# A graph layer and a mixture of experts on one core: own slots for page pairs, block ends without GpSimd's drain, branch numbers read inside the blocks, expert weights loaded later

## The chip, the cores and the metric

The kernel runs on one core of a Trainium2 chip, as one launch. A time is the device's time for one execution, in microseconds (us). The core has five engines with a queue each: TensorE (PE, with PEld for its weight loads), VectorE (DVE), ScalarE (ACT), GpSimd (POOL) and SyncE (SP), which here only issues transfers. Transfers run on 16 DMA engines. A name with a q behind it (POOLq, SPq) is what an engine's queue does itself: branches, semaphore waits, drains, loads of a register, issues of transfers.

## The reference

```python
x = x + _L0_gnn_ref(_layernorm(x), src, dst, ...)     # x: 3125 x 256, float32; 50000 edges, sorted by dst
x = x + _L0_ffn_ref(_layernorm(x)[None], ...)[0]
# _L0_gnn_ref
neigh = segment_sum(node_feats[src], dst, num_segments=n)
h = (1.0 + eps) * node_feats + neigh
h = relu(h @ W1 + b1) @ W2 + b2                         # 256 -> 512 -> 256
h = (h - mean) * rsqrt(var + BN_EPS) * gamma + beta     # statistics over all nodes
# _L0_ffn_ref
idx = argmax(xf @ router_w.T + router_b)                # one of 32 experts for each node
h = relu(xf @ W1[idx] + b1[idx])                        # 256 -> 64
out = relu(h @ W2[idx] + b2[idx])                       # 64 -> 256
```

## The kernel before, in words

The work stands in three blocks, one after the other. A block gives each engine a list of its own; the engines meet at its end, in a barrier for which GpSimd's queue first executes a drain. After each block every engine loads one number into a register (`values_load`) and branches on it: if a check failed, a slow version of the stage runs again. With these inputs no branch goes that way.

**Aggregation (lines 409 to 694, to 244.4 us).** The nodes are cut into 8 groups of 400 columns. For each group VectorE writes one-hot matrices (`onehots`, L242), TensorE multiplies them into counts (`build`, L272), ScalarE copies those out (`keep`, L317), and TensorE multiplies the counts of the group before with the node features (`sums`, L281) into `h_ps`; VectorE adds the result to `hT` (`add`, L254), two groups behind. TensorE goes through `tensor_group(0)` to `tensor_group(8)`. Before the last one it sums how many edges were found (L549 to L552), VectorE copies the sum to `total` (L691), and the branch of L701 and L702 reads it. Meanwhile SyncE, ScalarE and GpSimd cut the expert weights into two float16 halves and store them in DRAM.

**MLP (lines 831 to 1020, to 319.6 us).** The same 8 groups. `up` and `down` (L857, L869) are TensorE's, each of 24 matmuls, in the order up(g + 1), down(g). ScalarE makes the ReLU and the high halves, VectorE the low halves (`low`, `low_hid`), `keep` (the bias, then the statistics of the batch norm) and, before the last group, `check_bounds` (L969): 11 small operations and two sums on bounds of h, of the weights and of the expert weights. TensorE adds the two sums over the partitions (L895) between `down(6)` and `down(7)`, and VectorE copies them to `overflow` and `unfit`. SyncE loads the halves of the expert weights into `ew16` from the block's start on (L834 to L850). The branch of L1023 and L1024 reads `overflow`.

**Router and experts (lines 1451 to 1836, to the end).** The batch norm, the second layer norm and the router run over five batches of five tiles of 128 tokens. VectorE computes for each token its row in a table `by_expert` in DRAM, in which every page of 128 rows belongs to one expert, and GpSimd scatters the rows there (`dispatch`, L1495). When all 25 tiles have landed, SyncE loads the first 40 pages, two at a time: `FastPages.load` (L1155). The 20 pairs go through a pipeline over the engines: ScalarE and VectorE normalise a page each (`normalise`), TensorE turns both (`turn`), ScalarE and VectorE take high and low halves (`high`, `low`), VectorE copies the weights of the pair's two experts (`fetch`), TensorE multiplies (`up`, `down`), ScalarE makes the ReLU into `og` (`relu`), VectorE adds the page itself (`add`), and GpSimd scatters the two pages to the output (`scatter`, L1170). `xg` has 6 slots for pairs, `og` has 4:

```python
for j in range(PAIRS):                                   # FastPages.load, PAIRS = 20
    if j >= XSLOTS:                                      # 6
        sp.wait_ge(self.s_out[(j - XSLOTS) % OSLOTS], 32 * ((j - XSLOTS) // OSLOTS + 1))
    sp.dma_start(self.xg[:, j % XSLOTS], pages_of[:, 2 * j:2 * j + 2, :])
```

The wait is there because a scatter reads its row numbers out of the slot. GpSimd's last wait (L1179) is for all stores. The block's end (its lines carry L1359) and the branch of L2048 and L2049 close the program.

## Time and profile before

| | us |
|---|---|
| median of 3 runs | 490.28 |
| the three runs | 489.07, 490.28, 494.17 |
| the profiled execution | 491.76 |
| its span, first to last instruction | 490.1 |

| engine | busy us | share of the span |
|---|---|---|
| TensorE | 360.4 | 74% |
| VectorE | 341.8 | 70% |
| ScalarE | 242.0 | 49% |
| GpSimd | 161.6 | 33% |

The span is 1.7 us shorter than the time of the execution; all stamps count from its start. The shares of busy time are means over stages with different limits. The three blocks end at 244.4, 319.6 and 485.3 us. The granted clock of TensorE was 0.905 of full speed over the span (full is 2.4 GHz; the lower level, 0.5, is 1.2).

### The profile page before, as it was taken

Reading aid. Unit: us, or ns where it says so; the run is one execution under the profiler, and the core shown is the slowest. Engines: PE = TensorE matmul, PEld = TensorE weight load, DVE = VectorE, ACT = ScalarE, POOL = GpSimd, SP = SyncE. Lnnn points to the kernel's source line nnn. Section 1 sums busy time; section 2 is a strip of 40 time slices with the busy share of each in tenths; the row PEclk is TensorE's granted clock in tenths of the full one; section 3 lists DMA queues with packets and bytes.
Section 4 is the critical chain, followed back from the end, with each engine's and each line's share of the span. In section 5 each row is a group of like instructions: output and inputs, shape, how many; then the busy total and the mean of one; then the engine's idle time right before and its main releaser. Section 6 shows DMA issues by size and latency. Waiting matters only on the chain. (4 is left out here: it accounts for less than half of the span.)

```text
span 490.1 us, 8504 instructions
## 1 busy us (share of the span) xinstructions
PE 360.4 (74%) x2621; PEld 234.3 (48%) x2621; DVE 341.8 (70%) x765; ACT 242.0 (49%) x461; POOL 161.6 (33%) x165
## 2 busy tenths in 40 slices
PE   0026978999979999999869999837876137796650
PEld 0004555666646666665435555424443126575430
DVE  4799896769968999952048777676887526686640
ACT  1146774667555766652047574339543025455430
POOL 6740160007372839200000000020366705555560
PEclk9999997999989999999979999978888559878975
DMA  6850000699943231100089920000012242444410
GB/s 229 243 16 0 1 1 1 182 287 223 87 150 110 69 104 45 48 3 0 1 162 190 187 30 0 0 4 0 24 66 77 97 135 66 151 154 130 149 78 15
DMA packets 54596, 43.06 MB, mean 88 GB/s; under 512 B 24581, under 2 KB 48763, under 8 KB 54552
## 3 DMA queue, kind: packets, MB, share of 16 engines
q1 hardware_dynamic: 50600, 32.35, 31.0%
q0 software_dynamic: 3952, 10.17, 5.8%
q8 instruction: 22, 0.36, 0.4%
q14 instruction: 22, 0.18, 0.1%
HBM read 19.74 MB, written 20.14 MB: 81 GB/s over the span
## 5 line engine op out<-in xcount | busy, mean ns | idle before, releaser
L284 PE MATMUL h_ps<-at,xhl 128*128 (+1 forms) x800 | 151.4, 339 | 0.1
L323 ACT ACTIVATE at<-build_ps 128x500 f32 (+1 forms) x160 | 103.1, 728 | 58.0 <-PE build_ps L277 57.6
L284 PEld LDWEIGHTS h_ps<-at,xhl 128*128 (+1 forms) x800 | 76.7, 100 | 50.5 <-issue 5.1
L247 DVE TENSOR_TENSOR zoh<-iota,z 128x1008 f16<-128x1008 f16 x80 | 63.5, 794 | 28.1 <-PE build_ps L277 27.8
L247 DVE TENSOR_TENSOR soh<-iota,slo 128x1024 f16<-128x1024 f16 x80 | 74.7, 933 | 0.0
L277 PE MATMUL build_ps<-zoh,soh 128*128 128x126 f16 x640 | 54.4, 232 | 16.4 <-DVE soh L247 12.1
L277 PEld LDWEIGHTS build_ps<-zoh,soh 128*128 128x128 f16 x640 | 44.9, 104 | 30.9 <-DVE soh L247 11.3
L1174 POOL DMA_INDIRECT out_dram<-og,xg x40 | 41.9, 1049 | 43.4 <-DVE og L1328 36.1
L518 POOL TENSOR_SCALAR xs<-xs 128x1024 f32<-128x1024 f32 (+2 forms) x10 | 25.6, 2564 | 60.1 <-ACT xs L594 59.7
L864 PE MATMUL up_ps<-hs,w1s 128*128 128x400 f16 x192 | 35.6, 346 | 6.7 <-DVE hs L945 6.7
L1164 POOL MEMSET four<- 128x128 f16 x1 | 0.2, 204 | 113.2 <-POOLq L805 113.2
L1246 ACT ACTIVATE xn<-xg 128x256 f32<-128x256 f32 x20 | 12.0, 598 | 49.8 <-DMA xg<-by_expert 49.8
L1191 PE MATMUL x_ps<-ident,xn 128*128 128x128 f32 x80 | 16.4, 341 | 26.4 <-ACT xn L1246 26.3
L877 PE MATMUL down_ps<-hids,w2s 128*128 128x400 f16 x192 | 33.8, 333 | 0.0
L918 ACT ACTIVATE hid<-up_ps,b 128x400 f32<-128x400 f32 x32 | 19.0, 593 | 22.6 <-PE up_ps L864 22.6
L864 PEld LDWEIGHTS up_ps<-hs,w1s 128*128 128x128 f16 x192 | 19.4, 101 | 22.0 <-DVE hs L945 7.1
L1500 POOL DMA_INDIRECT by_expert<-xs,row x25 | 24.9, 998 | 8.9 <-issue 6.4
L1191 PEld LDWEIGHTS x_ps<-ident,xn 128*128 128x128 f32 x80 | 12.6, 212 | 30.1 <-ACT xn L1246 17.5
L505 POOL TENSOR_TENSOR xhl<-xs,xhl 128x1280 f16<-128x1280 f32 x5 | 14.4, 2884 | 35.2 <-ACT xhl L569 35.2
L1304 DVE TENSOR_SCALAR xn<-xg 128x256 f32<-128x256 f32 x20 | 8.3, 413 | 25.1 <-DMA xg<-by_expert 25.0
L877 PEld LDWEIGHTS down_ps<-hids,w2s 128*128 128x128 f16 x192 | 18.7, 98 | 13.6
L180 PE MATMUL h_ps<-ident,rowsf 128*128 128x128 f32 x10 | 3.4, 444 | 28.9 <-ACT rowsf L560 28.9
(217 smaller groups left out, 605.0 us busy)
## 6 DMA issues: line engine op xcount, KB each, us to landing
by_expert<-xs SPq DMA_DIRECT2D x1, 7224.0 KB, 35.3
xg<-by_expert SPq DMA_DIRECT2D x20, 259.0 KB, 3.1
xs<-in_L_ffn_W_dram SPq DMA_DIRECT2D x8, 512.0 KB, 4.2
halves<-xs SPq DMA_DIRECT2D x16, 256.0 KB, 3.1
xt<-in_x_dram SPq DMA_DIRECT2D x4, 640.0 KB, 5.2
ew<-halves SPq DMA_DIRECT2D x2, 1024.0 KB, 15.4
ew<-xs SPq DMA_DIRECT2D x1, 2048.0 KB, 20.2
w<-in_L_gnn_W_dram SPq DMA_DIRECT2D x2, 512.0 KB, 7.7
```

What stands on the lines that cost most here:

```text
L247: dve.tensor_tensor(to[:, u].rearrange("p b (i two) -> p b i two", two=2), iota16[:, 0:n].rearrange("p (i two) -> p i two", two=2).unsquee ...
L277: last = pe_.matmul(self.build_ps[:, u, b // QUAD, (b % QUAD) * ZP:(b % QUAD + 1) * ZP], self.soh[:, u, b, :], self.zoh[:, u, b, :], start ...
L284: last = pe_.matmul(self.h_ps[:, g % 2, k, 0:GN], xhl[:, bass.ds(t, 1), part, k * P:(k + 1) * P].rearrange("p a b -> p (a b)"), self.at[:, ...
L323: act_.activation(to.rearrange("p t (b r) -> p b t r", r=W), fr.rearrange("p b (t r) -> p b t r", r=W), ACT.Copy).then_inc(self.s_at, 1)
L505: pool_.tensor_tensor(xhl[:, t:t + n, 1, :], xs[:, t:t + n, 0:D], xhl[:, t:t + n, 0, :], ALU.subtract).then_inc(s_lo, 1)
L518: link(pool_.tensor_scalar(of, of, EWS, None, ALU.mult))
L864: last = pe_.matmul(up_ps[:, m, 0:GN], w1s[:, a, k, m * P:(m + 1) * P], hs[:, u, b, k, :], start=(k == 0 and i == 0), stop=(k == KD - 1 an ...
L877: last = pe_.matmul(down_ps[:, u, f, 0:GN], w2s[:, a, m, f * P:(f + 1) * P], hids[:, u, b, m, :], start=(m == 0 and i == 0), stop=(m == KH ...
L918: act_.activation(hid[:, u, m, :], up_ps[:, m, 0:GN], ACT.Relu, bias=b1[:, m:m + 1], scale=1.0 / (WSCALE * HSCALE), accum_out=hidsum[:, ba ...
L1174: pool_.indirect_dma_start(out, bass.IndirectOffsetOnAxis(ap=self.xg[:, j % XSLOTS, i, ID:DW].bitcast(I32), axis=0), self.og[:, j % OSLOTS ...
L1191: last = pe_.transpose(self.t_ps[:, j % 2, (i * KD + k) * P:(i * KD + k + 1) * P], self.xn[:, j % 2, i, :].rearrange("p (d k) -> p k d", k ...
L1500: pool_.indirect_dma_start(by_expert, bass.IndirectOffsetOnAxis(ap=row[0:n, t:t + 1], axis=0), xs[0:n, t, :], None).then_inc(s_disp, 16)
```

## The change

- `xg` is no longer a tile of 6 slots. Each of the 20 pairs has its own place: 12 in the tile `xs` and 8 in the tile `yT`. A load now waits for the load six pairs before it; six semaphores are used in turn, as before.
- Every block is made with `no_gpsimd_drain=True`. The barrier at its end stays.
- The number on which each branch decides is loaded by each engine at the end of its own list within the block, behind a wait for the number, and the branch (`If_ne`, `If_cmp`) compares that register. The range checks that `values_load` made on SyncE's queue go with it.
- The number of edges found is summed in group 4, after TensorE's first pair of steps (`COUNT_IN`, `sum_found`), into a column of `h_ps` that the groups leave free. VectorE copies it out at the end of its group 4, and TensorE waits for that before group 5.
- `check_bounds` is parted: the bounds of the weights are checked early in the MLP (`check_weights`), those of h and of the hidden values after the statistics of group 6. TensorE runs `down(7)` before the sum. VectorE copies the sum after the last two `keep_down` operations and before the last statistics.
- SyncE issues the loads of the expert weights when the first part of `up(0)` is done (`s_up`), not at the start of the block.

```diff
--- before.py
+++ after.py
@@ -117,6 +117,11 @@
+    ENG = mybir.EngineType
+    edges_seen = nc.alloc_registers("edges_seen")
+    breaches = nc.alloc_registers("breaches")
+    pages_used = nc.alloc_registers("pages_used")
...
@@ -308,8 +313,10 @@
-            def tensor_group(self, pe, g, split_ready=None):
+            def tensor_group(self, pe, g, split_ready=None, after_first=None):
                 self.pair(pe, g, 0, True, False, split_ready)
+                if after_first is not None:
+                    after_first()
...
@@ -406,9 +413,10 @@
-            block = ctx.enter_context(nc.Block())
+            block = ctx.enter_context(nc.Block(no_gpsimd_drain=True))
+            COUNT_IN = 4
...
@@ -518,6 +528,8 @@
+                pool.wait_ge(s_totalled, 1)
+                pool.reg_load(edges_seen[ENG.Pool], total[0:1, 0:1])
...
@@ -543,13 +555,19 @@
+                def sum_found():
+                    pe.wait_ge(s_found, 1)
+                    pe.wait_ge(one.s_h, KD * (COUNT_IN - 1))
+                    pe_.matmul(one.h_ps[0:1, COUNT_IN % 2, 0, 511:512], foundp[:], ones32[:], start=True, stop=True,
+                               skip_group_check=True).then_inc(s_sum, 1)
+
                 for g in range(2, GROUPS):
-                    one.tensor_group(pe, g)
-
-                pe.wait_ge(s_found, 1)
-                pe.wait_ge(one.s_at, 2 * STEPS * GROUPS)
-                pe_.matmul(one.build_ps[0:1, 0, 0, 0:1], foundp[:], ones32[:], start=True, stop=True)\
-                   .then_inc(s_sum, 1)
+                    if g == COUNT_IN + 1:
+                        pe.wait_ge(s_totalled, 1)
+                    one.tensor_group(pe, g, None, sum_found if g == COUNT_IN else None)
+
+                pe.wait_ge(s_totalled, 1)
+                pe.reg_load(edges_seen[ENG.PE], total[0:1, 0:1])
                 one.tensor_group(pe, GROUPS)
 
             @block.scalar
...
@@ -687,8 +707,11 @@
-                vec.wait_ge(s_sum, 1)
-                dve.tensor_copy(total[:], one.build_ps[0:1, 0, 0, 0:1]).then_inc(s_totalled, 1)
+                    if g == COUNT_IN:
+                        vec.wait_ge(s_sum, 1)
+                        dve.tensor_copy(total[:], one.h_ps[0:1, COUNT_IN % 2, 0, 511:512]).then_inc(s_totalled, 1)
+                vec.wait_ge(s_totalled, 1)
+                vec.reg_load(edges_seen[ENG.DVE], total[0:1, 0:1])
                 one.add(vec, GROUPS - 2)
...
-        everything = nc.values_load(total[0:1, 0:1], min_val=0, max_val=E)
-        with nc.If(everything != E):
+        with nc.If_ne(edges_seen, E):
             nc.all_engine_barrier()
...
             s_fetched = sem("expert_halves_in", ctx)
-            block = ctx.enter_context(nc.Block())
+            block = ctx.enter_context(nc.Block(no_gpsimd_drain=True))
 
...
+                sp.wait_ge(s_up, 1)
                 for h, (up_at, down_at) in enumerate(((UHI, DHI), (ULO, DLO))):
                     sp.dma_start(ew16[:, :, up_at:up_at + KD * EH],
...
@@ -848,6 +872,13 @@
                     sp.dma_start(ew16[EH + h:EH + h + 1, :, UB:UB + EH],
                                  halvesb1[h].rearrange("(a e n) -> a e n", a=1, e=NE)).then_inc(s_fetched, 16)
                 sp.wait_ge(s_fetched, 16 * 8)
+                sp.wait_ge(s_breaches, 1)
+                sp.reg_load(breaches[ENG.SP], overflow[0:1, 0:1])
+
+            @block.gpsimd
+            def _(pool):
+                pool.wait_ge(s_breaches, 1)
...
@@ -891,9 +922,11 @@
                 down(GROUPS - 2, 0, True)
+                down(GROUPS - 1, 1, True)
                 pe.wait_ge(s_broken, 2)
                 pe_.matmul(up_ps[0:1, 0, 0:2], ones32[:], brokenp[:], start=True, stop=True).then_inc(s_over, 1)
-                down(GROUPS - 1, 1, True)
+                pe.wait_ge(s_breaches, 1)
+                pe.reg_load(breaches[ENG.PE], overflow[0:1, 0:1])
 
...
@@ -955,45 +990,59 @@
-                def keep(g, u, n):
+                def keep_down(g, u):
                     for f in range(KD):
                         vec.wait_ge(s_down, g * KD + f + 1)
                         dve.tensor_scalar(yT[:, f, bass.ds(g * GN, GN)], down_ps[:, u, f, 0:GN],
                                           1.0 / (WSCALE * HSCALE), b2[:, f:f + 1], ALU.mult,
                                           ALU.add).then_inc(s_kept, 1)
+
+                def keep_stats(g, n):
                     for f in range(KD):
                         vec.wait_ge(s_kept, g * KD + f + 1)
...
+                both = hst[:].rearrange("p a (h s) -> p a h s", s=3)
+                bothw = wst[:].rearrange("p a (h s) -> p a h s", s=3)
+
+                def compare(cases):
+                    for i, (v, bound, n) in cases:
                         to = breaks[:, 0:n[0] * (n[1] if len(n) > 1 else 1)]
                         if len(n) > 1:
                             to = to.rearrange("p (a b) -> p a b", b=n[1])
                         link(dve.tensor_scalar(to, v, bound, 0.0, ALU.is_ge, ALU.add,
                                                accum_out=broken[:, i:i + 1]))
+
+                def check_weights():
+
+                    link(dve.tensor_tensor(squares[:, NH:NH + 4, :], bothw[:, :, :, 1], bothw[:, :, :, 1],
+                                           ALU.mult))
+                    compare((
+                        (2, (squares[:, NH:NH + 4, :], W_BOUND ** 2, (4, 2))),
+                        (3, (bothw[:, :, :, 2], W_BOUND ** 2, (4, 2))),
+                        (5, (ewsq[:, 0:GCH], EW1_SQUARES, (GCH,))),
+                        (6, (ewsq[:, GCH:2 * GCH], EW2_SQUARES, (GCH,))),
+                        (7, (ewsq[:, 2 * GCH:2 * GCH + 1], EB1_SQUARES, (1,))),
+                        (8, (ewsq[:, 2 * GCH + 1:2 * GCH + 2], EW2_SQUARES, (1,))),
+                    ))
+                    dve.tensor_reduce(brokenp[:, 1:2], broken[:, 5:9], AX.X, ALU.add).then_inc(s_broken, 1)
+
+                def check_bounds():
+
+                    vec.wait_ge(s_relu, GROUPS * KH)
+                    link(dve.tensor_tensor(squares[:, 0:NH, :], both[:, :, :, 1], both[:, :, :, 1], ALU.mult))
+                    compare((
+                        (0, (squares[:, 0:NH, :], H_BOUND ** 2, (NH, 2))),
+                        (1, (both[:, :, :, 2], H_BOUND ** 2, (NH, 2))),
+                        (4, (hidsum[:], 2 * H_BOUND, (GROUPS * KH,))),
+                    ))
                     dve.tensor_reduce(brokenp[:, 0:1], broken[:, 0:5], AX.X, ALU.add).then_inc(s_broken, 1)
-                    dve.tensor_reduce(brokenp[:, 1:2], broken[:, 5:9], AX.X, ALU.add).then_inc(s_broken, 1)
 
                 low(0, 0)
                 low(1, 1)
@@ -1002,6 +1051,7 @@
+                check_weights()
...
@@ -1012,16 +1062,19 @@
                 low_hid(GROUPS - 2, 0)
                 keep(GROUPS - 3, 1, GN)
                 low_hid(GROUPS - 1, 1)
+                keep(GROUPS - 2, 0, GN)
+                vec.wait_ge(s_stat, KD * (2 * GROUPS - 1))
                 check_bounds()
-                keep(GROUPS - 2, 0, GN)
+                keep_down(GROUPS - 1, 1)
                 vec.wait_ge(s_over, 1)
-                dve.tensor_copy(overflow[:], up_ps[0:1, 0, 0:1])
+                dve.tensor_copy(overflow[:], up_ps[0:1, 0, 0:1]).then_inc(s_breaches, 1)
                 dve.tensor_scalar(unfit[:], up_ps[0:1, 0, 1:2], float(BAD), None, ALU.mult)
-                keep(GROUPS - 1, 1, N - (GROUPS - 1) * GN)
-
-
-        breaches = nc.values_load(overflow[0:1, 0:1], min_val=0, max_val=P * 5 * GROUPS * KH)
-        with nc.If(breaches != 0):
+                keep_stats(GROUPS - 1, N - (GROUPS - 1) * GN)
+                vec.wait_ge(s_breaches, 1)
+                vec.reg_load(breaches[ENG.DVE], overflow[0:1, 0:1])
+
+
+        with nc.If_ne(breaches, 0):
...
@@ -1118,7 +1171,7 @@
-        XSLOTS = 6
+        LOADS = 6
...
-                self.xg = sb("xg", [P, XSLOTS, 2, DW], F32, ctx)
+                room = [v.rearrange("p (j i d) -> p j i d", i=2, d=DW)
+                        for v in (xs[:].rearrange("p t d -> p (t d)")[:, 0:T // 2 * 2 * DW],
+                                  yT[:].rearrange("p k n -> p (k n)")[:, 0:KD * NP // (2 * DW) * 2 * DW])]
+                self.xg = [room[0][:, j] for j in range(T // 2)] + [room[1][:, j] for j in range(PAIRS - T // 2)]
...
@@ -1155,10 +1211,9 @@
                 for j in range(PAIRS):
-                    if j >= XSLOTS:
-                        sp.wait_ge(self.s_out[(j - XSLOTS) % OSLOTS], 32 * ((j - XSLOTS) // OSLOTS + 1))
-                    sp.dma_start(self.xg[:, j % XSLOTS], pages_of[:, 2 * j:2 * j + 2, :])\
-                      .then_inc(self.s_in[j % XSLOTS], 16)
+                    if j >= LOADS:
+                        sp.wait_ge(self.s_in[j % LOADS], 16 * (j // LOADS))
+                    sp.dma_start(self.xg[j], pages_of[:, 2 * j:2 * j + 2, :]).then_inc(self.s_in[j % LOADS], 16)
 
...
@@ -1508,6 +1566,8 @@
+                pool.wait_ge(s_pages, 1)
+                pool.reg_load(pages_used[ENG.Pool], page_total[0:1, 0:1])
...
@@ -1831,9 +1895,11 @@
                 dve.tensor_copy(expert[:], expert_ps).then_inc(s_number, 1)
-                dve.tensor_tensor(page_total[:], total_ps, unfit[:], ALU.add)
+                dve.tensor_tensor(page_total[:], total_ps, unfit[:], ALU.add).then_inc(s_pages, 1)
                 vec.wait_ge(s_number, 1)
                 fast.combine(vec)
+                vec.wait_ge(s_pages, 1)
+                vec.reg_load(pages_used[ENG.DVE], page_total[0:1, 0:1])
 
...
-        pages_used = nc.values_load(page_total[0:1, 0:1], min_val=0, max_val=CHUNKS + BAD * (2 * GCH + 2) * P)
-        with nc.If(pages_used > FIRST):
+        with nc.If_cmp(pages_used, FIRST, "IS_GT"):
             nc.all_engine_barrier()
             with ExitStack() as ctx:
                 run_pages(0, CHUNKS, "_again", ctx)
```

The parts left out do the same for the other engines' register loads, for the other blocks, and for the other uses of `self.xg[j]`.

## Rows read from the trace of the kernel before

**Rows 1.** The chain that ended last, shares of the span by line (page).

```profile
DMA xg<-by_expert 4%; DMA out_dram<-og,xg 4%; PE x_ps L1534 2%; PE l_ps L1544 1%; POOL out_dram L1174 1%; PE y_ps L1523 1%; DMA by_expert<-xs,row 1%; PE x_ps L1191 1%; DVE og L1328 1%; POOL by_expert L1500 1%; DVE st L1718 1%; ACT xt L1659 1%; PE l_ps L1207 1%; ACT yT L1648 1%; ACT lT L1677 0%
```

**Rows 2.** Waits of the page stage by engine, then SyncE's queue: total, times, longest.

```profile
ACT xn L1246 <- DMA xg<-by_expert: 49.8, 13, 23.3
...
SPq L1160 <- DMA out_dram<-og,xg: 56.2, 14, 12.7
```

**Rows 3.** The same chain in order of time: start, us, what.

```profile
409.71 3.05 DMA out_dram<-og,xg
```

**Rows 4.** VectorE in the page stage: start, us, line, operation, out<-in.

```profile
409.67 0.67 DVE L1328 TENSOR_TENSOR og<-og,xg 128x512 f32<-128x512 f32 x1
410.27 0.40 DVE L1304 TENSOR_SCALAR xn<-xg 128x256 f32<-128x256 f32 x1
410.59 0.64 DVE L1296 COPY wc<-ew 128x832 f16 x2
...
412.10 0.67 DVE L1328 TENSOR_TENSOR og<-og,xg 128x512 f32<-128x512 f32 x1
```

**Rows 5.** GpSimd: start, us, what [idle before]; then its scatters: busy us, mean ns.

```profile
408.20 1.20 POOL L1174 DMA_INDIRECT out_dram<-og,xg  x1 [15.38 <-DVE og L1328]
409.71 1.65 POOL L1174 DMA_INDIRECT out_dram<-og,xg  x1 [0.30 <-issue]
411.67 1.94 POOL L1174 DMA_INDIRECT out_dram<-og,xg  x1 [0.30 <-issue]
...
448.92 1.45 POOL L1174 DMA_INDIRECT out_dram<-og,xg  x1 [0.80 <-DVE og L1328]
...
477.21 0.96 POOL L1174 DMA_INDIRECT out_dram<-og,xg  x1 [0.30 <-DMA out_dram<-og,xg]
...
L1174 POOL DMA_INDIRECT out_dram<-og,xg x40 | 41.9, 1049 | 43.4 <-DVE og L1328 36.1 <-issue 7.0 <-DMA out_dram<-og,xg 0.3
```

**Rows 6.** Busy us (x) of PE, PEld, DVE, ACT, POOL; clock, DMA share, GB/s.

```profile
402.00:403.00 1.00, 1.00 (x8) 0.61 (x6) 0.68 (x2) 1.00 (x3) 0.00 (x0) 0.50 1.02 354
```

**Rows 7.** GpSimd's queue: ns min/median/max, first to last start.

```profile
L1359 POOLq DRAIN  x1: 5374/5374/5374, 479.9 to 479.9; - x1
...
L1179 POOLq EVENT_SEMAPHORE  x2: 17/30/43, 477.1 to 479.6; - x2
...
L334 POOLq DRAIN  x1: 1667/1667/1667, 206.8 to 206.8; - x1
```

**Rows 8.** The load of the page count on GpSimd's queue.

```profile
L2048 POOLq TENSOR_LOAD <-page_total x1: 302/302/302, 485.4 to 485.4; - x1
```

**Rows 9.** After the aggregation: ScalarE's load, TensorE's branch, ScalarE's first work.

```profile
L701 ACTq TENSOR_LOAD <-total x1: 480/480/480, 244.6 to 244.6; - x1
...
L833 PEldq COMPARE_BRANCH  x1: 4068/4068/4068, 245.3 to 245.3; - x1
...
247.94 1.63 ACT L903 ACTIVATE hs<-hT 128x800 f16<-128x800 f32 x2 [22.07 <-issue]
```

**Rows 10.** The end of the MLP and VectorE's load behind it.

```profile
311.06 0.20 DVE L976 TENSOR_TENSOR squares<-hst 128x32 f32<-128x32 f32 x1
...
313.67 0.19 PE L895 MATMUL up_ps<-brokenp,ones 128*1 128x2 f32 x2 [0.71 <-DVE brokenp L996]
313.80 4.23 PE L877 MATMUL down_ps<-hids,w2s 128*128 128x400 f16 x24
...
318.07 0.63 DVE L961 TENSOR_SCALAR yT<-down_ps,b 128x400 f32<-128x400 f32 x1 [1.40 <-PE down_ps L877]
...
L1023 DVEq TENSOR_LOAD <-overflow x1: 324/324/324, 319.8 to 319.8; - x1
```

**Rows 11.** TensorE at a lower clock: two turns, and their stretch.

```profile
428.73 1.13 PE L1191 MATMUL x_ps<-ident,xn 128*128 128x128 f32 x4 [2.62 <-ACT xn L1246]
...
432.68 1.06 PE L1191 MATMUL x_ps<-ident,xn 128*128 128x128 f32 x4
...
430.00:435.00 5.00, 5.00 (x38) 4.19 (x36) 4.39 (x11) 2.92 (x6) 2.40 (x3) 0.51 0.41 132
```

67 lines of the change are left out of this document (33 added, 34 removed).

## The prediction

> **What bounds the kernel now.** The chain of waits that ended last comes first. Its largest shares are two transfers of the page stage, the load of a pair of pages and the scatter of its output [rows 1]. The waits, by engine, say who stands behind them: ScalarE's normalise waits 49.8 us for the load (23.3 of them for the first, which nothing here moves), and SyncE's queue, which issues the load, waits 56.2 us in 14 pieces for the scatter of an older pair [rows 2]. The same chain in order of time shows the loop: a scatter that holds the chain for 3.05 us to its landing, after which the next load is issued [rows 3]. So a pair starts when a slot of xg comes free, and that takes the whole way through the pipeline. Between the first scatter (408.20) and the last landed one (479.6) lie 71.4 us, for 20 pairs.
>
> How fast are the engines when the loads are there? That is the first stretch, for which six slots were filled at once. VectorE adds pair after pair 2.43 us apart (409.67 to 412.10) [rows 4]. A scatter on GpSimd takes 0.96 us at its shortest and 0.30 us passes before the next, so a pair of them takes 2.52 us [rows 5]. GpSimd is the slower of the two by a little, and its first three scatters took 1.20, 1.65 and 1.94 us.
>
> **Part 1, a slot for every pair.** The wait of SyncE on the scatter goes; a load waits only for the load six before it. 20 loads of 265 KB at the 354 GB/s of the stretch in which the first six were under way [rows 6] are 15 us, done by about 413, when three or four of 40 scatters are out. The loads are then no bound. What is late next is GpSimd's queue. Its first scatter stays at 408.20, since everything before it is as it was. The sum: three scatters as they are (4.79 us), 37 at a length that I have to choose, 39 gaps of 0.30 us (11.7), and 1.42 us from the last scatter's end (478.17) to the landed store (479.6) [rows 5, 7].
>
> The length is the one unknown of weight. Bound below: 0.96, that of the last one, which had VectorE idle beside it. Bound above: 1.60, the mean of the first three, the only ones that ran wholly beside a busy VectorE. The mean over all 40 is 1.05 [rows 5]. I take 1.08, near to that mean, for this reason: GpSimd is the slower engine, so the four og slots fill, and VectorE is then paced by it. An og slot is free 1.42 us after a pair's second scatter, the ReLU (0.6) and the add (0.67) follow, and the normalise and the two copies come 2.7 us after that scatter: just where the first scatter of the next pair but one begins. That costs it about 0.25 us, a pair 2.8 us. So 4.79 + 40.0 + 11.7 = 56.5; 408.20 + 56.5 + 1.4 = 466.1 in place of 479.6: **13.5 us less**. With 0.96 it is 18.0 less, with 1.60 for all 40 (64.0 + 11.7, to 485.3) 5.7 more.
>
> A rule of the Trainium skill speaks against the change ("SBUF — State Buffer", section "Who interferes with whom"): it says that VectorE's copies and tensor_scalars, in their two-port modes, lock GpSimd out of a port that it shares with it, and by the same page it writes the descriptors of its transfers through that port. By that rule, the trace agrees in part: the scatter at 409.71 ran beside the add and the copy at 410.59, and took 1.65 us; but the one at 411.67 met no copy in its time and took 1.94 [rows 4, 5].
>
> TensorE needs no price of its own at full clock: its work for a pair lies inside VectorE's 2.43 us in that stretch. The move of xg into xs and yT changes no instruction: both were last read before the dispatch landed, which SyncE awaits. The four og slots are kept, and their turn (0.6 + 0.67 + 0.3 + 2.5 + 1.4 = 5.5 us for a pair, against 4 x 2.8) does not bind; even a landing of 4.6 us, three more, would be covered.
>
> **Part 2, blocks closed without GpSimd's drain.** At the end of the program the drain on GpSimd's queue takes 5.374 us, after all stores have landed, and all five engines wait for it [rows 7]. It goes: **5.4 us less**. The block ends before save nothing by this: GpSimd's drain of the aggregation was over at 208.5, 36 us before that block's end [rows 7], and in the MLP it has no work. The bound on the other side is zero, if whatever GpSimd finishes in that time is waited for by the end of the program instead.
>
> **Part 3, branch numbers read inside the blocks.** Each block end was followed by a load of one number on every engine, 0.30 us at the last branch, 0.48 (ScalarE) at the first, 0.32 (VectorE) at the second [rows 8, 9, 10]. They now run in the queues before the barrier, while VectorE's last operations execute. ScalarE's first operation of the MLP, at 247.94, follows its load by 2.8 us, in which the trace shows no wait, and I count that as staying. TensorE's branch ends at 249.4 and its first matmul waits until 249.89 for hs: 0.5 us of room, the same as what is saved, if the branch itself also starts earlier [rows 9]. So 0.5, 0.3 and 0.3: **1.1 us less**.
>
> The edge count moves from the end of the aggregation into group 4: one matmul of the kind of that at 313.67, 0.19 us [rows 10], on TensorE, which is the bound there, and as much less before the last group, where it stood. Nil, and 0.2 us either way. The new wait of TensorE before group 5 has VectorE's copy in front of it, and that copy stands ahead of the one-hots that group 5 needs anyway: at most 0.15 us.
>
> **Part 4, the end of the MLP.** TensorE's last 24 matmuls began at 313.80, because the count of breaches stood before them: VectorE's checks (from 311.06 on) and the sum at 313.67, for which TensorE had waited 0.71 us. Without it they begin at 312.96: 0.84 us. Given back: the copy of the sums (about 0.2 us) now stands between VectorE's last keep and the last statistics. The checks of the h statistics, five operations of 0.2 us, lie where VectorE waited 1.40 us for the last matmuls. **0.65 us less** [rows 10]. The weight checks, 8 operations of about 0.2 us, go to the start of the MLP, beside TensorE, whose matmuls fill that stage and find their operands ready. If that cover were gone they would cost 1.6 us.
>
> **Part 5, expert weights later.** The four large loads start 6 us later, at the first finished up product (252), and end at about 296 for 290. Their first reader is the page stage. Nil; if they shared something with the fetch of code at 245 to 249, a few tenths more are gained, under the 0.5 us of TensorE's room.
>
> **The sum.** The profiled execution took 491.76 us, 1.5 more than the median of 490.28. 491.76 - 13.5 - 5.4 - 1.1 - 0.65 = 471.1; measured from the median it would be 469.6. I forecast 470.5.
>
> **Rivals.**
> 1. Scatters stay long beside a dense VectorE. For: the first three. Against: of the 37 after them the longest took 1.45 (448.92). With a mean of 1.33 for the 37, between 1.05 and 1.60, the stage ends at 475.3, and the time is 480.3; with 1.60 for all it is 490.3. If the normalise and the two copies of each pair held GpSimd up for their whole length, a pair would cost 2.52 + 0.40 + 0.64 = 3.56 us, and the time would be 485.5. Chance of the three together 0.17. (The last of them is the rule of the Trainium skill, "SBUF — State Buffer", taken whole.)
> 2. The drain's 5.4 us are only moved: 476.5. For: nothing in the trace says what GpSimd does in it. Against: all its semaphores had been met. 0.13.
> 3. TensorE stays at 1.2 GHz. At a granted clock of 0.51 a pair takes it 3.95 us (428.73 to 432.68) [rows 11]. 19 pairs of that from the first add's end (407.93) end at 483.0, the stores at 486.9: 7.3 more, in all 491.9. For: that stretch follows a gap of 2.6 us on TensorE. Against: such gaps come from the loads, and after them pairs come without one. 0.06.
> 4. The side of slower: every scatter as long as the second and third, 1.80 us on average: 72.0 + 11.7 from 408.20, landed at 493.3, 13.7 more, in all 498.3. It decides from a mean of 1.64 us, where it has eaten the 7.15 us that the other parts bring. 0.03.
> 5. The loads still come one by one, because something other than the slot paces them: only the 7.15 us are gained, 484.6. Against: DMA moved 354 GB/s with the first six in flight [rows 6]. 0.04.
>
> The forecast has 0.57, by itself 464 to 475. The range for 8 in 10 is 463 to 483: a mean of 0.96 gives 466.6, or 465.1 by the median, and 2 us are for what I priced at nothing; above 483 lie the far part of rival 1, and rivals 3 to 5. A change of 1% (4.9 us) is about what a measurement tells from none. Faster by more: the forecast, rivals 2 and 5, most of rival 1, 0.88. Within it: the rest of rival 1 and rival 3, 0.09. Slower: 0.03.
>
> **What would show it.** In the changed kernel's trace the 20 loads should land by about 414, SyncE's wait for the scatter be gone, and GpSimd be busy from 407 on with gaps of 0.30 us only; its mean scatter is the number to read. If instead it waits for VectorE, and VectorE for TensorE, rival 3 holds. No drain of several us may stand on GpSimd's queue after the last scatter, and from the landed store to the end there should be 4.8 us in place of 10.5. From VectorE's last add of the aggregation to ScalarE's first copy 3.1 us should pass, not 3.6. The forecast is wrong if the mean scatter is over 1.3 us, or if the loads are spread over the stage.

## The result, and the profile after

The changed kernel takes 474.75 us (median of four runs, 473.44 to 478.43) against 492.23 for the kernel before in the same comparison: a ratio of 0.966, 95% interval 0.958 to 0.975. In a second comparison it took 472.24 against 488.11, 0.967 (0.963 to 0.970). The forecast was 470.5. The profiled execution has a span of 476.6 us for 490.1.

The chain that ended last, by line, of the changed kernel (it answers to [rows 1]):

```profile
POOL out_dram L1229 4%; PE l_ps L1604 2%; DMA out_dram<-og,yT 2%; DMA by_expert<-xs,row 1%; DMA out_dram<-og,xs 1%; PE x_ps L1594 1%; DVE st L1782 1%; PE y_ps L1583 1%; DVE xs L1787 1%; DVE og L1383 1%; POOL by_expert L1558 1%; ACT lT L1739 1%; DVE wc L1351 1%; ACT og L1322 1%; PE x_ps L1246 1%
```

The load of a pair has gone from it, and GpSimd's scatter (L1229) has come to the top. The kernel's waits in the page stage (waiter, whom it waited for, total us, times, longest):

```profile
ACT xn L1301 <- DMA xs<-by_expert: 23.3, 2, 23.2
POOL out_dram L1229 <- DVE og L1383: 18.5, 8, 16.3
...
ACT og L1322 <- DMA out_dram<-og,xs: 10.1, 10, 1.6
```

Of the 49.8 us in [rows 2] the 23.3 of the first load are left, which nothing in the change moves, and SyncE's 56.2 us for the scatter are not in the list any more. ScalarE's ReLU waits for an output slot instead: the four slots are full, and GpSimd sets the pace. All 20 loads are issued within 14.4 us, a new one as soon as the sixth before it has landed (ns min/median/max, first to last start), and the transfers run at 362 GB/s (busy us of PE, PEld, DVE, ACT, POOL; clock, DMA share, GB/s):

```profile
L1216 SPq DMA_DIRECT2D xs<-by_expert x12: 368/438/471, 401.1 to 408.4; - x12
L1216 SPq DMA_DIRECT2D yT<-by_expert x8: 368/368/1180, 409.2 to 415.5; - x8
```

```profile
412.00:413.00 1.00, 1.00 (x16) 0.90 (x16) 0.73 (x2) 1.00 (x3) 0.00 (x0) 1.00 1.09 362
```

GpSimd, answering to [rows 5], in order of time and then by group:

```profile
413.24 1.20 POOL L1229 DMA_INDIRECT out_dram<-og,xs  x1 [16.35 <-DVE og L1383]
414.74 1.66 POOL L1229 DMA_INDIRECT out_dram<-og,xs  x1 [0.30 <-issue]
416.70 2.83 POOL L1229 DMA_INDIRECT out_dram<-og,xs  x1 [0.30 <-issue]
419.84 2.12 POOL L1229 DMA_INDIRECT out_dram<-og,xs  x1 [0.31 <-issue]
...
469.44 0.96 POOL L1229 DMA_INDIRECT out_dram<-og,yT  x1 [0.30 <-DMA out_dram<-og,yT]
```

```profile
L1229 POOL DMA_INDIRECT out_dram<-og,xs x24 | 29.8, 1241 | 23.4 <-DVE og L1383 17.9 <-issue 5.5
L1229 POOL DMA_INDIRECT out_dram<-og,yT x16 | 15.5, 968 | 4.9 <-issue 4.0 <-DVE og L1383 0.6 <-DMA out_dram<-og,yT 0.3
```

All 39 gaps are 0.30 or 0.31 us. The first scatter comes 5.0 us later than in [rows 5], the third takes 2.83 us and the next two 2.12 each. VectorE beside them, which answers to [rows 4]:

```profile
417.13 0.67 DVE L1383 TENSOR_TENSOR og<-og,xs 128x512 f32<-128x512 f32 x1
417.73 0.40 DVE L1359 TENSOR_SCALAR xn<-xs 128x256 f32<-128x256 f32 x1
418.06 0.64 DVE L1351 COPY wc<-ew 128x832 f16 x2
418.62 0.67 DVE L1366 SCALAR_TENSOR_TENSOR xlo<-x_ps,xhi 128x512 f16<-128x512 f32 x1
419.23 0.40 DVE L1375 SCALAR_TENSOR_TENSOR hlo<-l_ps,hhi 64x256 f16<-64x256 f32 x1
419.56 0.67 DVE L1383 TENSOR_TENSOR og<-og,xs 128x512 f32<-128x512 f32 x1
...
421.98 0.67 DVE L1383 TENSOR_TENSOR og<-og,xs 128x512 f32<-128x512 f32 x1
```

Here VectorE has no gap, and the first two of the three long scatters end just where it begins an add: 416.70 + 2.83 = 419.53 at the add of 419.56, 419.84 + 2.12 = 421.96 at that of 421.98. In this stretch one scatter passes for each pair of VectorE's.

The end, on GpSimd's queue, answering to [rows 7]; then TensorE's last branch:

```profile
L1234 POOLq EVENT_SEMAPHORE  x2: 17/30/43, 469.3 to 471.9; - x2
```

```profile
L1414 POOLq EVENT_SEMAPHORE  x2: 17/17/17, 472.1 to 472.2; - x2
```

```profile
bacc.py:44 PEldq COMPARE_BRANCH  x1: 4237/4237/4237, 472.4 to 472.4; - x1
```

From the landed stores (471.9) to the barrier 0.3 us pass, with no drain. All but 0.5 us of the 4.7 that are left to the end are TensorE's branch past the code for the case that pages overflow.

### The profile page after: what moved, and what is told of

It is laid out like the page before. It is cut to its first block and busy times, and to the rows that moved or that the text cites. A ratio compares the mean times of both kernels' runs of the same rounds, so it can differ in the third digit from the quotient of the medians.

```text
span 476.6 us, 8506 instructions
## 1 busy us (share of the span) xinstructions
PE 358.9 (75%) x2621; PEld 230.9 (48%) x2621; DVE 338.7 (71%) x765; ACT 242.3 (51%) x461; POOL 164.5 (35%) x165
## 5 line engine op out<-in xcount | busy, mean ns | idle before, releaser
L282 PE MATMUL build_ps<-zoh,soh 128*128 128x126 f16 x640 | 55.1, 234 | 17.8 <-DVE soh L252 12.3
L1229 POOL DMA_INDIRECT out_dram<-og,xs x24 | 29.8, 1241 | 23.4 <-DVE og L1383 17.9
L515 POOL TENSOR_TENSOR xhl<-xs,xhl 128x1280 f16<-128x1280 f32 x5 | 14.4, 2889 | 34.7 <-ACT xhl L587 34.7
L1246 PE MATMUL x_ps<-ident,xn 128*128 128x128 f32 x80 | 15.1, 319 | 14.2 <-ACT xn L1301 13.1
L989 DVE SCALAR_TENSOR_TENSOR hids<-hid,hids 128x400 f16<-128x400 f32 x32 | 17.4, 570 | 9.8 <-ACT hids L946 9.7
L263 DVE SCALAR_TENSOR_TENSOR hT<-h_ps,hT 128x400 f32<-128x400 f32 x16 | 8.4, 569 | 19.6 <-PE h_ps L289 19.2
L1322 ACT ACTIVATE og<-y_ps 128x512 f32<-128x512 f32 x20 | 11.9, 597 | 16.9 <-DMA out_dram<-og,xs 10.1
```

Of the source, the lines that this page charges most:

```text
L282: last = pe_.matmul(self.build_ps[:, u, b // QUAD, (b % QUAD) * ZP:(b % QUAD + 1) * ZP], self.soh[:, u, b, :], self.zoh[:, u, b, :], start ...
L989: dve.scalar_tensor_tensor(out=hids[:, u, 1, m, :], in0=hid[:, u, m, :], scalar=HSCALE, in1=hids[:, u, 0, m, :], op0=ALU.mult, op1=ALU.sub ...
L1229: pool_.indirect_dma_start(out, bass.IndirectOffsetOnAxis(ap=self.xg[j][:, i, ID:DW].bitcast(I32), axis=0), self.og[:, j % OSLOTS, i, :], ...
L1246: last = pe_.transpose(self.t_ps[:, j % 2, (i * KD + k) * P:(i * KD + k + 1) * P], self.xn[:, j % 2, i, :].rearrange("p (d k) -> p k d", k ...
```

## The experiments

These are the kernels by stage, each from its own profile, in us: the start of VectorE's last add of the aggregation; from there to the start of the last dispatch scatter; to the first output scatter; to the end of the last; to the end of the span.

| kernel | last add | to last dispatch | to first scatter | to last scatter's end | to the end |
|---|---|---|---|---|---|
| before | 243.26 | 148.00 | 16.94 | 69.97 | 11.9 |
| no_drain | 237.84 | 151.71 | 18.02 | 68.83 | 6.5 |
| own_slots | 240.44 | 149.85 | 17.90 | 56.81 | 11.9 |
| both_big | 238.83 | 150.04 | 17.81 | 57.81 | 6.7 |
| changed | 245.58 | 149.74 | 17.92 | 57.16 | 6.2 |
| changed, again | 239.79 | 150.26 | 17.88 | 56.45 | 6.3 |
| warm | 239.96 | 150.03 | 16.09 | 58.80 | 2.3 |
| pad_end | 237.03 | 149.48 | 17.94 | 56.70 | 2.4 |

**The parts alone.** own_slots is the kernel before with the new `xg` and `load` and nothing else. no_drain is the kernel before with

```diff
-            block = ctx.enter_context(nc.Block())
+            block = ctx.enter_context(nc.Block(no_gpsimd_drain=True))
```

at all nine blocks, and both_big has both.

> The kernel before with the own slots alone (part 1). Theory A, the parts add up: the stage from the first scatter to the landed stores takes 58.7 us as in the changed kernel, in place of 71.4, so 490.3 - 12.7 = 477.6 us. The rival, that the drain at the end overlaps part of what the slots gain (GpSimd's last scatters are denser, so that its drain finds more to do): the drain takes over 6 us and the time is above 479. The 5.0 us by which the changed kernel's first scatter came later (413.24 against 408.20): if they are arrival times that differ from run to run, this kernel shows a first scatter anywhere between 407 and 414; if a small part of the change caused them, it is at 408.

Measured: 477.58 us, ratio 0.976 (0.972 to 0.980). The stage shrinks to 56.8 us, and the drain at the end takes what it took in [rows 7]:

```profile
L1361 POOLq DRAIN  x1: 5374/5374/5374, 466.7 to 466.7; - x1
```

Theory A holds, and the drain is no longer for denser scatters: 5374 ns in both. That the time itself, 477.58, meets the forecast 477.6 is luck in part: the kernel before took 488.11 in this comparison and not 490.3, so that the slots brought 10.5 us by the medians (11.8 by the ratio, with 1.9 either way) for the 12.7 forecast.

> The kernel before with the blocks closed without GpSimd's drain alone (part 2). Theory A, the drain does work that nobody waits for: 5.4 us less, 484.9 us, and 4.8 to 5.2 us from the landed store to the end. The rival, that the time only moves (rival 2 of the prediction): 490 us, with a wait of some 5 us elsewhere at the end.

Measured: 482.03, ratio 0.987 (0.984 to 0.990), 6.1 us less, with 1.7 either way. The tail is 5.4 us shorter (6.5 for 11.9), and no wait has taken the drain's place. Rival 2 of the prediction is refuted.

> Parts 1 and 2 together, without the reads inside the blocks, the count in group 4, the reordered end of the MLP and the later expert weights. Theory A, these small parts are worth 1 to 1.8 us together: 472.2 us by the stages, and about 1.5 above the changed kernel of the same comparison. Rival B, the small parts delay the stages ahead of the page stage by the 5 us seen: first scatter at 408, and this kernel 3 us or more faster than the changed one.

> The changed kernel once more, beside the other three on one chip. Theory A: 473 to 475 us, and its first scatter within 3 us of that of the kernel with parts 1 and 2 alone, with pauses of TensorE in the aggregation at 138 to 142 us that differ in length from run to run. Rival B: the first scatter again at 413, and at 408 in the one with parts 1 and 2 alone.

Measured: 471.55, ratio 0.966 (0.963 to 0.969), and 472.24, ratio 0.967 (0.963 to 0.970). The changed kernel's first scatter is at 407.93 this time and the other's at 406.68, so rival B falls: between the two profiles of one and the same kernel it moved by 5.3 us, all of it ahead of the last add of the aggregation (245.58 and 239.79). Theory A's 1 to 1.8 us for the small parts do not show either. The comparison of the two kernels is good to 2 us or so, and so can't exclude them; the traces say more, below.

Where the aggregation differs, the profiles show. In the aggregation ScalarE waits for loads of expert weights, and TensorE stops behind it. First the kernel before, then the changed one (in the table, 243.26 and 245.58):

```profile
ACT xs L594 <- DMA xs<-in_L_ffn_W_dram: 3.4, 2, 2.1
```

```profile
141.03 0.78 PE L277 MATMUL build_ps<-zoh,soh 128*128 128x126 f16 x8 [2.71 <-ACT at L323]
```

```profile
ACT xs L612 <- DMA xs<-in_L_ffn_W_dram: 4.8, 2, 3.4
```

```profile
142.00 1.02 PE L282 MATMUL build_ps<-zoh,soh 128*128 128x126 f16 x8 [4.00 <-ACT at L330]
```

ScalarE's longest wait for a load is 1.3 us longer and TensorE's stop 1.3 us longer, and after the stop TensorE is at the lower clock: the eight matmuls take 1.02 us for 0.78, and the granted clock is 0.50 from 142 to 146 in the changed kernel, from 142 to 144 in the one before. In the no_drain profile the pauses there are 0.83 and 0.16 us, the clock stays at 1.00, and its last add is 5.4 us earlier than in the kernel before. In the second profile of the changed kernel ScalarE waits 0.5 us in all for these loads, TensorE doesn't stop there, and the last add is 5.8 us earlier than in the first.

**Why scatters 3 to 5 are long.** Each of these kernels is the changed one with one thing turned. og8 is

```diff
-        OSLOTS = SLOTS // 2
+        OSLOTS = 8
...
                     pool.wait_ge(self.s_sum, j + 1)
+                    if j >= 4:
+                        pool.wait_ge(self.s_out[(j - 4) % OSLOTS], 32 * ((j - 4) // OSLOTS + 1))
```

> The changed kernel with eight output slots in place of four; each scatter also waits for the scatter of the pair four before it, as the four slots made it do before. Theory D: in the page stage a scatter takes 2.1 to 2.8 us while VectorE has no gap (scatters 3, 4 and 5 of the changed kernel), and 0.96 us once VectorE has to wait for an output slot. With twice the slots VectorE (2.43 us a pair) runs dense until eight pairs are made that are not out (its 16th pair, GpSimd's 8th), so 14 to 16 scatters are long instead of 3: 11 x 1.16 = 12.8 us more, some 485 us, slower than with four slots. Rival L: the long scatters come from the burst of page loads (until 6 us after the first scatter): still three long ones, 472 us. Rival N: nothing binds the first scatters but their own work, and more slots change nothing or gain up to 1 us.

Measured: 484.07 us, ratio 0.980 (0.973 to 0.987), against 0.967 with four slots. GpSimd in that profile, from the third scatter on (the ten from 417.58 to 439.41 all take 2.12):

```profile
414.44 2.83 POOL L1231 DMA_INDIRECT out_dram<-og,xs  x1 [0.30 <-issue]
417.58 2.12 POOL L1231 DMA_INDIRECT out_dram<-og,xs  x1 [0.30 <-issue]
...
439.41 2.12 POOL L1231 DMA_INDIRECT out_dram<-og,xs  x1 [0.30 <-issue]
441.83 1.41 POOL L1231 DMA_INDIRECT out_dram<-og,xs  x1 [0.31 <-issue]
443.55 0.96 POOL L1231 DMA_INDIRECT out_dram<-og,xs  x1 [0.30 <-issue]
```

More buffers made it slower, as theory D said: 11 scatters over 2 us in place of 3, for some 15 forecast, and a stage of 66.5 us for 56.5. They go on for 20 us after the last load has landed (418.5), so rival L is out.

og3 has `OSLOTS = 3` and nothing else.

> The changed kernel with three output slots. Theory D: VectorE has to wait for a slot a pair earlier, so one or two of the three long scatters become short: 1.2 to 2.3 us less, 470 to 471 us; a slot's turn is 0.60 + 0.67 + 2.52 + 2.5 = 6.3 us against three pairs of 2.53 = 7.6, which does not bind. Rival L (loads): 472 us, the same three long ones. If the turn binds after all, GpSimd's gaps exceed 0.30 us and the time is above 473.

Measured: 472.30, ratio 0.956 (0.949 to 0.963). The two scatters of 2.12 are gone, as theory D said, but four later ones are 1.4 to 1.7, and the stage is 56.95 us: no gain there. The ratio is below the 0.967 of four slots, and the intervals touch only at the edge; but the two are from different comparisons. og3's own time is the changed kernel's (472.30 and 472.24), and it is the kernel before that took 494.34 us here for 488.11 there. The trace shows nothing that a gain could come from.

loads2 has `LOADS = 2`.

> The changed kernel with two page loads under way at a time instead of six, so that they are spread over some 50 us. Theory D: the long scatters are unchanged as long as the loads feed VectorE (2.4 us a pair): 472 us. Rival L: with a third of the transfers under way the scatters 3 to 5 are shorter than 1.5 us, 468 to 469 us. In both, if a pair's load comes later than every 2.53 us, the stage is paced by it and the time rises.

Measured: 476.65, ratio 0.964 (0.957 to 0.972). Scatters 3 to 5 are 2.83, 2.12 and 2.12 again. The stage is 2.7 us longer than in the second profile of the changed kernel (59.15 for 56.45), with three more long ones at scatters 14 to 16 (1.57, 2.12, 1.58). Rival L is refuted.

tiny_fetch, in `fetch`:

```diff
-                    dve.tensor_copy(self.wc[:, j % WSLOTS, i, :],
-                                    ew16[:, bass.ds(e, 1), :].rearrange("p a n -> p (a n)")).then_inc(self.s_wc, 1)
+                    w = FWC if j < WSLOTS else 2
+                    dve.tensor_copy(self.wc[:, j % WSLOTS, i, 0:w],
+                                    ew16[:, bass.ds(e, 1), 0:w].rearrange("p a n -> p (a n)")).then_inc(self.s_wc, 1)
```

> The changed kernel with VectorE's copies of expert weights cut to two columns from the fifth pair on, so that the later pairs are multiplied by the weights of earlier ones: VectorE has 0.6 us less to do in a pair. If those copies (by theory P they hold up GpSimd's scatters, as the Trainium skill's page on the SBUF has it of VectorE's copies) are the cause, no scatter is over 1.5 us: 5 us less, 467 us. By theory D, in which it is the lack of a gap and not the kind of operation, the scatters get short only so far as gaps of VectorE appear: with TensorE at 2.1 us a pair they appear at once, so this run tells P and D apart only if long scatters remain. Rival L: three long scatters as before, 472 us.

Measured: 469.66, ratio 0.949 (0.940 to 0.958). No scatter is over 1.56 us and the stage is 53.2 us, 3.3 less, not 5. VectorE's work does it; which of its operations, this run can't say. stt_fetch is to say it:

```diff
-                    dve.tensor_copy(self.wc[:, j % WSLOTS, i, :],
-                                    ew16[:, bass.ds(e, 1), :].rearrange("p a n -> p (a n)")).then_inc(self.s_wc, 1)
+                    w = ew16[:, bass.ds(e, 1), :].rearrange("p a n -> p (a n)")
+                    dve.scalar_tensor_tensor(out=self.wc[:, j % WSLOTS, i, :], in0=w, scalar=1.0, in1=w,
+                                             op0=ALU.mult, op1=ALU.max).then_inc(self.s_wc, 1)
```

> The changed kernel with the copies of expert weights (two of 128x832 in 0.65 us, 40 in all) made by a scalar_tensor_tensor of the tile with itself, which gives the same values in an operation of another kind; by the other scalar_tensor_tensors' 0.68 us for 512 columns it takes about 1.0 us each, so that VectorE needs some 3.8 us for a pair and never has a gap. Theory D, any dense VectorE holds up GpSimd to one scatter for each pair of VectorE's: scatters of 3 to 3.5 us recur through the whole stage. Theory P, only operations of the copies' kind do: no scatter over 1.7 us; the stage is then VectorE's, 20 x 3.8 = 76 us, and the time 490 us under P and over 500 under D.

Measured: 490.03, ratio 1.007 (1.003 to 1.010). GpSimd:

```profile
409.05 2.79 POOL L1229 DMA_INDIRECT out_dram<-og,xs  x1 [16.28 <-DVE og L1384]
412.14 3.91 POOL L1229 DMA_INDIRECT out_dram<-og,xs  x1 [0.30 <-issue]
416.36 3.10 POOL L1229 DMA_INDIRECT out_dram<-og,xs  x1 [0.30 <-DVE og L1384]
...
424.84 1.86 POOL L1229 DMA_INDIRECT out_dram<-og,xs  x1 [0.30 <-issue]
427.01 1.25 POOL L1229 DMA_INDIRECT out_dram<-og,xs  x1 [0.30 <-issue]
```

Neither theory holds whole. The time and the stage are those of P (490 us, and 74.9 for its 76): VectorE has no gap in the 62 us from the first scatter on and needs 3.72 us for a pair. But P's limit of 1.7 us for a scatter is broken: without any copy the first three are longer than ever. One operation of the copies' kind is left for each pair, the normalise of 0.40 us, and that is no room for 3.91. D is wrong in saying that one scatter passes for each pair: from the fifth to the 29th they come as 1.86 and 1.25 by turns, two in VectorE's 3.72 us (the 30th takes 3.15).

Nor is this run a clean test of the kind of operation: the copy reads one tile from the SBUF, its substitute reads that tile twice, so that a second input came in with the new kind. And the lack of a gap alone isn't enough to make scatters long. In the changed kernel itself VectorE has no gap from 438.85 to 448.87, and the seven scatters that begin in that time take 0.96 to 1.57 us. What happens there is seen at VectorE's copies:

```profile
441.95 0.97 POOL L1229 DMA_INDIRECT out_dram<-og,xs  x1 [0.30 <-issue]
```

```profile
442.32 0.77 DVE L1351 COPY wc<-ew 128x832 f16 x2
```

The two copies take 0.77 us here for the 0.64 beside the long scatters: the first takes 0.36 as ever, the second 0.48, and it ends at 443.09, 0.17 us behind the scatter's end. All four of this kernel's copies over 0.44 us (the longest takes 0.60) end 0.17 or 0.18 us behind a scatter's end. So the delay goes both ways. Either the scatter is drawn out over VectorE's work, or it goes through in about 0.96 us and a copy is late. VectorE's scalar_tensor_tensors are never drawn out (0.67 to 0.69 us for 512 columns in all fourteen profiles).

What is left is weaker than either theory: a scatter that meets a VectorE without gaps can take two to four times its 0.96 us, and by how much depends on how the two fall together. What decides between a long scatter and a late copy stays open.

prefetch has `WSLOTS = 10`, and in `combine`:

```diff
+                for j in range(EARLY):
+                    if j % 2 == 0:
+                        es_ = experts_of(2 * j)
+                    for i in range(2):
+                        fetch(es_[(2 * j + i) % 4], j, i)
...
+                    f = j + EARLY - 4
+                    if EARLY <= f < PAIRS:
...
+                            fetch(es_[(2 * f + i) % 4], f, i)
```

with `EARLY` 10 as well.

> The changed kernel with ten slots of expert weights in place of four; VectorE copies those of the first ten pairs while it waits for the first page (388 to 398), and none in the four pairs that it makes first, so that it has no copy to do beside scatters 1 to 8. If the copies are what makes scatters 3 to 5 long: those take under 1.5 us, 3 us less, as in the kernel with the copies cut, 469 us. If the long ones only move to the stretch in which copies begin again, 472 us. Rival: VectorE starts the first page late because of the copies (20 x 0.33 = 6.5 us in 10 us), first scatter more than 18.3 us behind the last dispatch.

Measured: 470.72, ratio 0.965 (0.959 to 0.970). Scatters 1 to 9 are 0.96 to 1.43 us. VectorE copies again from 414.55 on; its first two pairs of copies are late (0.77 and 0.80 us), and then three scatters in a row, from 420.87 on, are 1.98, 2.83 and 2.12. The stage is 56.8 us. They were put off, not taken away, and they end where VectorE has its next gap (2.7 us, at 428.5).

**The clock and the last branch.**

warm is the changed kernel with three groups of matmuls whose result nobody reads, of 6, 18 and 40 (here the last two):

```diff
+                def warm(n):
+                    for _ in range(n):
+                        pe_.matmul(y_ps[:, 0, 0:GN], ew16[:, 0, 0:P], ew16[:, 0, 0:GN], start=True, stop=True,
+                                   skip_group_check=True)
+
+                warm(18)
                 pe.wait_ge(s_c, 11)
...
+                warm(40)
                 fast.multiply(pe)
```

> The changed kernel with matmuls whose result nobody reads, in three places where TensorE stood idle before work at 1.2 GHz: 6 at the end of the MLP, 18 before the router's first transposes, 40 before the first page. Theory W, the time between the end of the MLP and the first scatter depends on the clock that TensorE has after its pauses (from the first transpose of the router to the last dispatch it took 67.0 to 70.8 us in six profiles): the transposes that took 4.88 us at a granted 0.50 take 2.5 to 3.5, the router 66 us or less; the first scatter comes 16 us behind the last dispatch in place of 17.9; 4 to 5 us less, 468 us. Rival V, VectorE and ScalarE bound both stretches: within 1 us of the changed kernel, 472.

Measured: 468.29, ratio 0.962 (0.956 to 0.968). The way to the first scatter is 1.8 us shorter (16.09), TensorE's clock being 1.00 from 392 on. The router is no shorter (69.97 us from its first transpose to the last dispatch, for 69.9): its clock falls in the next pause, at 326.8, comes back at 333.7 and falls again at 344. And the stage is 2.3 us longer: another scatter of 2.83 us appears, the eighth, in a second stretch of 7.4 us in which VectorE has no gap. Theory W fails as a sum. The gain that there is stands at the very end:

```profile
bacc.py:44 PEldq COMPARE_BRANCH  x1: 335/335/335, 466.9 to 466.9; - x1
```

That branch took 4.1 to 4.4 us in the twelve profiles of the kernels above. pad_end asks whether the place of the branch in TensorE's program makes the difference:

> The changed kernel with 64 matmuls of one column behind TensorE's last one of the page stage; nobody reads their result, and they run where TensorE is done and GpSimd still scatters. In twelve of thirteen profiles TensorE's last branch takes 4.1 to 4.4 us and is the end of the program; in the one of the kernel with 64 matmuls more in other places it took 0.34 us. Theory Q, what counts is where the branch and its target lie in TensorE's program, and 64 instructions' room moves them: the branch takes under 0.5 us here too, 3.9 us less than the changed kernel, a ratio of 0.959 to the kernel before. Rival X, it was the other clock or the other timing of that kernel, or chance: 4.2 us again, ratio 0.967.

```diff
                     down(j)
+                for _ in range(64):
+                    pe_.matmul(self.t_ps[0:1, 0, 0:1], self.four[:, 0:1], self.four[:, 0:1], start=True, stop=True)
```

Measured: 468.63, ratio 0.963 (0.959 to 0.968).

```profile
bacc.py:44 PEldq COMPARE_BRANCH  x1: 422/422/422, 463.2 to 463.2; - x1
```

The trace says Q: 0.42 us, and the tail is 2.4 us for 6.2. The time is between the two forecasts and its interval holds both, so by the runs alone the gain isn't settled. A third case of the kind was in the change itself. TensorE's branch behind the MLP took 3.3 to 3.9 us in the four kernels without the small parts, and 0.34 or 0.43 in the ten with them. First the kernel before, then the changed one:

```profile
L1453 PEldq COMPARE_BRANCH  x1: 3865/3865/3865, 320.2 to 320.2; - x1
```

```profile
L1509 PEldq COMPARE_BRANCH  x1: 430/430/430, 321.4 to 321.4; - x1
```

It brought next to nothing, since TensorE had to wait there anyway: from the end of `down(7)` to the router's first transpose 6.2 or 6.3 us passed without the small parts and 6.1 with them (warm aside, which has work there). At the end of the program nothing runs beside the branch.

Of the versions that do the whole work, og3 (0.956), warm (0.962) and pad_end (0.963) have the lowest ratios; each is faster than the kernel before, and none is shown to be faster than the changed one, since the intervals meet.

## Why the prediction was right, point by point

**Part 1, own slots.** The mechanism held in each step: loads issued by 415.5, GpSimd the bound, gaps of 0.30 us, VectorE paced by it. In its own stage the forecast was 56.5 us and 57.16 were measured. The mean of the 37 scatters behind the first three is 1.07 us ((45.3 - 5.7) / 37), for the 1.08 chosen, but not by the reasoning given, and so with some luck: not each pair lost a quarter of a microsecond, but scatters 4 and 5 lost 1.16 each and most of the others nothing. The first three took 5.69, not 4.79. There the reading of [rows 4, 5] was wrong: the prediction took the three as running wholly beside a busy VectorE and 1.60 as the bound above, but the third ended at 413.61, and VectorE had nothing to do from 412.77 on. With work beside it to its end it took 2.83.

Rival 1 in its whole form, by the rule of the Trainium skill ("SBUF — State Buffer", section "Who interferes with whom"), had 3.56 us for a pair, and 2.86 were measured (57.16 / 20). The rule itself is neither refuted nor shown to be the whole cause. The copies that end 0.17 us behind a scatter speak for it. The long scatters of stt_fetch do not speak against it, because by the same section an instruction of VectorE with two inputs in the SBUF also contends with a GpSimd instruction that reads the SBUF, and the substitute had two such inputs. So has VectorE's add, and the scatter at 411.67, which the prediction held against the rule because it met no copy, met the add at 412.10 [rows 4, 5]. Rival 1's other part, that a dense VectorE lengthens scatters, is real, and og8 shows that the four output slots keep that time short.

**The step that failed** is "Its first scatter stays at 408.20, since everything before it is as it was". It came at 413.24. The profiled execution took 478.43 us for the 471.1 of the sum, 7.3 more, and the table says where. 2.3 are the aggregation, whose end differs by 8.6 us between the profiles of the table (237.0 to 245.6). 1.7 more stand between the last add and the last dispatch, where 1.45 less had been forecast: 3.2 of the miss. There the way to the router's first transpose is 1.2 us shorter and the router 2.9 longer; the profile that the forecast was read from has the shortest router of all fourteen (67.0). 1.0 is the way from the last dispatch to the first scatter: 17.8 to 18.0 us in six profiles, with and without the change, while I had read it from the one that shows 16.9. The stage adds 0.7. The median of the first comparison lies 3.7 below this execution, so that it misses the forecast 470.5 by 4.25. Of these 1.95 are the kernel before, whose median in that comparison is 492.23 and not 490.28.

**Part 2, the drain.** 5.4 us forecast; 6.1 (with 1.7 either way) in the runs of the part alone, 5.4 in the trace. Right.

**Parts 3 and 4.** The seams gave about what was worked out. From the last add of the aggregation to VectorE's first work of the MLP the four profiles without these parts have 5.58 to 5.81 us, and the ten with them 4.85 to 5.74, on average 5.70 and 5.11: 0.6, for 0.5 forecast. From there to the end of `down(7)` it is 69.25 and, in nine of the ten (warm has matmuls of its own there), 68.70 on average: 0.55 of the 0.65. From that end to the router's first transpose TensorE's pause fell from 6.24 to 6.32 us to 6.10: under 0.2, for 0.3. The tail fell from 6.5 or 6.7 to 6.3 on average (6.1 to 6.5): 0.3. VectorE's wait for the last matmuls is 0.80 us for the 1.40 of [rows 10].

```profile
319.36 0.63 DVE L996 TENSOR_SCALAR yT<-down_ps,b 128x400 f32<-128x400 f32 x1 [0.80 <-PE down_ps L908]
```

Yet the whole way from the last add to the last dispatch is no shorter: 148.0 to 151.7 us in the four without, 149.1 to 150.5 in those nine, 149.9 and 149.8 on average. The router takes it back. From its first transpose to the last dispatch it took 67.0, 68.4, 68.5 and 70.8 us without the small parts (68.7 on average) and 69.6 to 70.4 in the nine with them (69.9). First the changed kernel's first product of the router, then that of both_big:

```profile
336.71 3.40 PE L1604 MATMUL l_ps<-xT,rwT 128*32 128x320 f32 x8
```

```profile
331.73 2.62 PE L1546 MATMUL l_ps<-xT,rwT 128*32 128x320 f32 x8
```

In both TensorE starts the router at a granted 0.50; the clock is back at 1.00 about 12 us after the first transpose in both_big and own_slots, and 13.5 after it in the changed kernel. In the nine profiles with the small parts this product takes 3.2 to 3.5 us; without them 2.5 to 2.7 in three and 3.9 in one. That points to the small parts as the cause, but with four profiles against nine, and one of the four longer than all the nine, it isn't shown; which of them it would be, and why the clock comes back later, stays open.

**Part 5, weights later.** Nothing was seen of it either way, and it wasn't tried alone.

The parts were to bring 20.65 us. In the first comparison they brought 17.5, with 4 either way, in the second 15.9, with 1.8 either way; the second is the sharper. Of the difference 1.45 are the small parts ahead of the page stage, and about 1 is the stage, which without the slots is 70.0 us in one profile and 68.8 in the other. The remaining 2.3 are hardly more than the comparison can tell.

## What to carry to other kernels

Read the stretches ahead of the one that you change in more than one profile before you call them fixed: here two profiles of one kernel put the first scatter 5.3 us apart, as much as the second largest part. When an engine is let run free, ask what it does to its neighbour: the buffers that bound VectorE's lead also bounded the time for which it held GpSimd up, and twice as many cost 10 us in the stage. And a gain of a microsecond ahead of a pause of TensorE can be gone behind it: here it was, in a router that ran longer at the lower clock.

## What the runs showed that I had not expected

- GpSimd's drain at a block end took 5.374 us in [rows 7] and the same in own_slots, with a denser row of scatters before it; in both all stores had landed when it began.
- A scatter of 128 rows of 1 KB takes 0.96 us on GpSimd plus 0.30 before the next. Beside a VectorE without gaps ten in a row took 2.12 (og8), one for each 2.43 us of it; but beside a VectorE just as dense seven took 0.96 to 1.57 (the changed kernel, from 438.9 on), and there copies were late instead.
- TensorE's last branch took 4.1 to 4.4 us in twelve profiles and 0.34 and 0.42 in the two with 64 more matmuls ahead of it, and the branch behind the MLP fell from 3.3 to 3.9 us to 0.34 to 0.43 with the small parts. That the place in TensorE's program decides fits all three and was forecast for pad_end; it isn't shown by itself, and which places are good these runs don't tell.
- TensorE stopped for 6.1 us ahead of the router (from 314.1 on in the second profile of the changed kernel). Its granted clock fell to 0.50 in that pause, at 316.5, and stayed there until 333.6, 13.4 us into the router's work, which itself has pauses.
